# Perceiver block on one core: order of maxima, values and products, and of the tail's PSUM banks

## The diff under test

- `load_key_rows` takes one pair of heads and loads its three blocks together, once both halves of the key are there; there is one semaphore per pair, and the maxima of a pair wait for its own.
- In the order of uses two value blocks instead of four come ahead of the spread of maxima; the other uses are spread among the maxima, the first `F` with them.
- The values of batch 1 are computed in the prologue and no longer in step 0.
- The products of key tiles t-2 and t-1 are issued together in odd steps (t-1 alone in step 1), those of tiles 11 and 12 at the end; P has four buffers instead of three, counted over all batches.
- In the tail W_O reads `combT` in place, so VectorE's copy `fetch` is gone; `project` stands before the turn `Z3`; the uses of the four banks follow a table, `TBANKS`, with one wait each.

```diff
@@ key_side_order
-    early, after = 4, 4
+    early, after = 2, 4
     last = k[-after:]
-    return v[:early] + [("F",)] + spread(v[early:] + k[:-after], maxima) + last[:2] + [("M",)] + last[2:]
+    others = v[early:early + 2] + [("F",)] + v[early + 2:] + k[:-after]
+    return v[:early] + spread(others, maxima) + last[:2] + [("M",)] + last[2:]
@@ load_key_rows
-def load_key_rows(sp, keys, par, o, low):
-    for p in range(4 * o, 4 * o + 4):
-        r = 32 * (p % 4)
-        for blk in ((2,) if low else (0, 1)):
-            src = keys.Kl if low else keys.Kh
-            sp.dma_start(keys.KS[par][32 * blk:32 * blk + 32, p, 0:NKEY],
-                         src[r:r + 32, o, 0:NKEY]).then_inc(keys.ks_full[o][par], 16)
+def load_key_rows(sp, keys, par, p):
+    r = 32 * (p % 4)
+    for blk, src in ((0, keys.Kh), (1, keys.Kh), (2, keys.Kl)):
+        sp.dma_start(keys.KS[par][32 * blk:32 * blk + 32, p, 0:NKEY],
+                     src[r:r + 32, p // 4, 0:NKEY]).then_inc(keys.ks_full[p], 16)
@@ load_rows (the same in the setup block)
                         sp.wait_ge(k_high, q.total(COUNT["K"], NG * (o + 1)))
-                        load_key_rows(sp, keys, q.par, o, False)
                         sp.wait_ge(out_ring["K"], q.total(COUNT["K"], NG * (o + 1)))
-                        load_key_rows(sp, keys, q.par, o, True)
+                        for p in range(4 * o, 4 * o + 4):
+                            load_key_rows(sp, keys, q.par, p)
@@ attention_block
-        PR = [sb(f"PR{i}", [P, NPAIR * P], F32) for i in range(3)]
+        PR = [sb(f"PR{i}", [P, NPAIR * P], F32) for i in range(4)]
         def p_buf(b, t):
-            return (t + b.par) % 3
+            return (b.n * KT + t) % 4
@@ key_use of scalar
-                    if kind not in "KV" or q.back == 0:
+                    if kind not in "KV" or (kind == "V" and q.back == 1):
                         return
...
-                    if kind == "K":
+                    if kind == "K" or q.back == 0:
                         q = r
...
-                            act.wait_ge(ks_full[o][1 - q.par], 16 * 12 * (q.half + q.par))
+                            for p in range(4 * o, 4 * o + 4):
+                                act.wait_ge(ks_full[p], 16 * 3 * q.n)
@@ key_use of tensor
-                    if (kind == "K" and r is None) or (kind == "F" and q.back < 2) or (kind in "KV" and q.back == 0):
+                    if ((kind == "K" and (r is None or q.back == 0)) or (kind == "F" and q.back < 2)
+                            or (kind == "V" and q.back == 1)):
                         return
...
-                    if kind == "K":
+                    if kind == "K" or (kind == "V" and q.back == 0):
                         q = r
...
-                        if p % 4 == 0 and g == 0:
-                            pe.wait_ge(ks_full[p // 4][q.par], 16 * 12 * (q.half + 1))
+                        if g == 0:
+                            pe.wait_ge(ks_full[p], 16 * 3 * (q.n + 1))
+                        if p == 0 and g == 0:
                             pe.wait_ge(qs_full[q.n % 3], 16 * QS_LOADS * (q.n // 3 + 1))
@@ step of tensor
-                        if t >= 1:
-                            products(b, t - 1)
+                        if t % 2:
+                            for before in range(max(t - 2, 0), t):
+                                products(b, before)
...
-                    products(b, KT - 1)
+                    for before in (KT - 2, KT - 1):
+                        products(b, before)
@@ tail
+TBANKS = {
+    3: [("O", 0), ("X", 1), ("CR", 0), ("CK", 3)],
+    1: [("Z1", 0), ("Y", 0), ("CK", 1), ("Z3", 0), ("FC", 2)],
+    2: [("X", 0), ("Z2", 0), ("CK", 2), ("FC", 0), ("FC", 3)],
+    0: [("X", 2), ("CK", 0), ("CV", 0), ("FC", 1), ("FP", 0)],
+}
...
-                def fetch(s, g):
-                    dve.tensor_copy(cb[s][:], combT[:, :, bass.ds((NS * g + s) * GTOK, GTOK)]).then_inc(cb_in[s], 1)
...
-                    by_tokens(s, g, "O", cb[s], wo, NC)
+                    by_tokens(s, g, "O", combT, wo, NC, at=(NS * g + s) * GTOK)
@@ pair of tensor
-                    after = not (isinstance(gx, int) and gx == 0)
-                    channel_keys(y, gy, lambda: turn_in(x, gx, after))
-                    keys(x, gx, after)
+                    channel_keys(y, gy, lambda: turn_in(x, gx))
+                    keys(x, gx)
                     channel_values(y, gy)
                     values(x, gx)
+                    if more:
+                        project(y, gy + 1)
                     turn(y, gy, "Z3", NLN * gy + 3)
                     feed_in(y, gy)
-                    if more:
-                        project(y, gy + 1, True)
                     turn_back(x, gx)
```

More of the change, by code:

```diff
@@ L108, in previous_in_slot @@
         absent = ((kind == "K" and batch == q.n and not with_k) or (kind == "F" and batch < 2)
-                  or (kind in "KV" and batch == 0))
+                  or (kind == "K" and batch == 0) or (kind == "V" and batch == 1))
         if not absent:
-            first = {"K": -1, "F": 2}.get(kind, 0)
+            first = -1 if kind == "K" or (kind == "V" and batch == 0) else 2 if kind == "F" else 0
             return kind, (batch - first) * COUNT[kind] + j + 1
@@ L285, in perceiver_kernel @@
                         k_high=st2.enter_context(nc.semaphore("k_high")),
-                        ks_full=[pair2(f"ks_full{o}") for o in range(NC)], qs_full=[st2.enter_context(nc.semaphore(f"qs_full{i}")) for i in range(3)],
+                        ks_full=[st2.enter_context(nc.semaphore(f"ks_full{p}")) for p in range(NPAIR)], qs_full=[st2.enter_context(nc.semaphore(f"qs_full{i}")) for i in range(3)],
                         rows_set=st2.enter_context(nc.semaphore("rows_set")), k_rows_set=pair2("k_rows_set"))
@@ L356, in _ @@
                     sp.wait_ge(k_high, NG * (o + 1))
-                    load_key_rows(sp, keys, 0, o, False)
                     sp.wait_ge(out_ring["K"], NG * (o + 1))
-                    load_key_rows(sp, keys, 0, o, True)
+                    for p in range(4 * o, 4 * o + 4):
+                        load_key_rows(sp, keys, 0, p)
                 for o in range(NC):
@@ L457, in keep_high @@
                     if g == 0 and i >= nk:
-                        act.wait_ge(keys.ks_full[o][0], 16 * 12)
+                        for p in range(4 * o, 4 * o + 4):
+                            act.wait_ge(keys.ks_full[p], 16 * 3)
                     high_keys(act, keys.Kh, ps_t[i % 4], bk_c, o, g).then_inc(k_high, 1)
@@ L602, in p_buf @@
         def p_buf(b, t):
-            return (t + b.par) % 3
+            return (b.n * KT + t) % 4
         def p_before(b, t):
-            if t >= 3:
-                return t - 3, 0
-            return max(s for s in range(KT) if (s + 1 - b.par) % 3 == (t + b.par) % 3), 1
+            tile = b.n * KT + t - 4
+            return divmod(tile, KT) if tile >= 0 else None
         with nc.Block() as block:
@@ L702, in key_use @@
                     kind, a, j = NUMBERED[n]
-                    if kind not in "KV" or q.back == 0:
+                    if kind not in "KV" or (kind == "V" and q.back == 1):
                         return
                     if kind == "K":
-                        if r is None:
+                        if r is None or q.back == 0:
                             return
                     bank = ring[ring_slot(q, n)]
-                    if kind == "K":
+                    if kind == "K" or q.back == 0:
                         q = r
@@ L726, in step @@
                     for t in range(KT):
-                        s, before = p_before(b, t)
-                        if b.back >= before:
-                            act.wait_ge(pv_done, (b.n - before) * KT + s + 1)
+                        before = p_before(b, t)
+                        if before is not None:
+                            n, s = before
+                            act.wait_ge(pv_done, n * KT + s + 1)
                         m = rows(t)
@@ L1062 @@
 TCOUNT = {k: sum(u[0] == k for u in TUSES) for k in TKINDS}
+TBANKS = {
[4 rows of a table added]
+}
 def tail_bank(kind, j):
-    return TUSES.index((kind, j)) % TRING
+    return next(k for k, uses in TBANKS.items() if (kind, j) in uses)
 def tail_before(kind, j):
-    n = TUSES.index((kind, j)) - TRING
-    return TUSES[n] if n >= 0 else None
+    uses = TBANKS[tail_bank(kind, j)]
+    n = uses.index((kind, j))
+    return uses[n - 1], n == 0
 def tail_block(nc, w, out, ident, xN, combT, wfc, wfp, wo, cols):
@@ L1109, in tail_block @@
         top, sT, lT, pT, aT, mT = (both(n, [P, NC, GTOK]) for n in ("top", "sT", "lT", "pT", "aT", "mT"))
-        cb = kT
         rw = lT
@@ L1125, in tail_block @@
         preset = sem("preset")
-        cb_in, y_out, again = sems("cb_in"), sems("y_out"), sems("again")
+        y_out, again = sems("y_out"), sems("again")
         ln_stat, ln_aggr, ln_eps, ln_rstd, ln_out = (
@@ L1525, in entry @@
```

(30 more changed lines are left out.)

## What the kernel has to compute

```python
x = x + xattn(layernorm(x), ctx, ctx, W_Q, b_Q, ...)   # softmax(q k / 4) v, then @ W_O + b_O
x = x + attn(layernorm(x), ...)                        # time mix: k, v, sigmoid(r), a running wkv; then channel mix
x = x + ffn(layernorm(x), ...)                         # ternary weights and a low-rank term, relu squared, projection
...
def xattn(Q, K, V, ...):
    q, k, v = split_heads(Q @ W_Q + b_Q), split_heads(K @ W_K + b_K), split_heads(V @ W_V + b_V)
    weights = softmax(einsum('bhqd,bhkd->bhqk', q, k) / 4)
    return einsum('bhqk,bhkd->bhqd', weights, v) ... @ W_O + b_O
```

## The kernel as it stood

| | us |
|---|---|
| median of 3 runs | 1756.23 |
| profiled execution, its own time | 1760.09 |
| its span in the trace | 1757.9 |
| TensorE (PE) busy | 1611.8 (92%) |
| VectorE (DVE) busy | 1126.1 (64%) |
| ScalarE (ACT) busy | 972.5 (55%) |
| GpSimd (POOL) busy | 286.4 (16%) |

### Profiler output for the unedited kernel

The page is one execution under the profiler, slowest core; times in us unless marked ns, Lnnn a source line. Parts: engine busy times, 40 slices in busy tenths (PEclk is TensorE's granted clock), DMA queues, the critical chain, the costliest instruction groups (busy, mean ns, idle before and its releaser), DMA issues. The chain is left out here.

```text
span 1757.9 us, 53914 instructions
## 1 busy us (share of the span) xinstructions
PE 1611.8 (92%) x23612; PEld 1158.1 (66%) x23612; DVE 1126.1 (64%) x2204; ACT 972.5 (55%) x1713; POOL 286.4 (16%) x231
## 2 busy tenths in 40 slices
PE   5899999999999999999999999999974688888887
PEld 3367666666766666677666667766653577777766
DVE  5655666666566666655666666566675677777871
ACT  3366666666666666666666666666533344444442
POOL 3531112211111221111112111111001011111100
PEclk9899999999999999999999999999976799999999
DMA  6434444333444443344444334443312000000000
GB/s 201 135 99 115 119 108 131 105 98 103 115 114 117 107 129 98 99 114 116 115 105 135 98 98 111 113 116 72 83 34 72 0 7 7 7 7 7 5 3 12
DMA packets 84249, 150.67 MB, mean 86 GB/s; under 512 B 41744, under 2 KB 50208, under 8 KB 84016
## 3 DMA queue, kind: packets, MB, share of 16 engines
q1 hardware_dynamic: 82896, 146.65, 31.4%
q10 hardware_dynamic: 1120, 0.59, 0.1%
HBM read 64.29 MB, written 4.19 MB: 39 GB/s over the span
## 5 line engine op out<-in xcount | busy, mean ns | idle before, releaser
L781 DVE TENSOR_REDUCE mx<-ring 128x1 f32<-128x512 f32 x768 | 477.8, 681 | 73.0 <-PE ring L925 73.0
L734 ACT ACTIVATE PR<-sc 128x512 f32<-128x512 f32 (+1 forms) x832 | 451.4, 596 | 105.4 <-PE sc L953 105.1
L673 POOL TENSOR_TENSOR cTl<-ctx_w,cTh 128x1024 f16<-128x1024 f32 x120 | 198.8, 1657 | 911.8 <-ACT cTh L699 905.6
L969 PE MATMUL out_ps<-PR,V 128*32 128x64 f32 x13312 | 285.3, 223 | 3.1
L969 PEld LDWEIGHTS out_ps<-PR,V 128*32 128x32 f32 x13312 | 213.0, 110 | 112.7 <-issue 88.4
L925 PE MATMUL ring<-KS,QS 96*128 96x512 f16 x768 | 250.8, 388 | 11.3 <-DVE mx L781 6.8
L192 DVE SCALAR_TENSOR_TENSOR Kl<-ring,bk_c,Kh 128x512 f16<-128x512 f32 x240 | 152.1, 634 | 166.2 <-ACT Kh L187 166.1
L953 PE MATMUL sc<-QS,KS 128*128 128x128 f16 (+1 forms) x3328 | 256.2, 220 | 1.2 <-DVE QS L804 0.9
L953 PEld LDWEIGHTS sc<-QS,KS 128*128 128x128 f16 (+1 forms) x3328 | 218.2, 99 | 55.2 <-issue 2.0
L187 ACT ACTIVATE Kh<-ring,bk_c 128x512 f16<-128x512 f32 x240 | 142.8, 595 | 197.4 <-PE ring L165 195.0
L180 PE MATMUL ring<-wvh,cTh 128*128 128x256 f16 x806 | 221.1, 274 | 0.0
(11 more groups left out here) (193 smaller groups left out, 1852.9 us busy)
## 6 DMA issues: line engine op xcount, KB each, us to landing
ctx_w<-in_ctx_T SPq DMA_DIRECT2D x32, 1601.0 KB, 7.0
KS<-Kh SPq DMA_DIRECT2D x512, 100.1 KB, 2.2
KS<-Kl SPq DMA_DIRECT2D x256, 100.1 KB, 2.2
QS<-q_rows SPq DMA_DIRECT2D x192, 16.0 KB, 1.9
xN<-in_x SPq DMA_DIRECT2D x4, 512.0 KB, 10.8
out_dram<-res SPq DMA_DIRECT2D x8, 256.0 KB, 2.1
q_rows<-qh SPq DMA_DIRECT2D x2, 512.0 KB, 2.6
q_rows<-ql SPq DMA_DIRECT2D x2, 512.0 KB, 3.1
```

Source lines behind the costliest of these rows:

```text
L673: pool.tensor_tensor(cTl[n % 2][:, :, w], ctxT[n % 2][:, :, w], cTh[n % 2][:, :, w], ALU.subtract).then_inc(ctx_split, 1)
L734: act.activation(PR[p_buf(b, t)][0:m, 512 * (j % 2):512 * (j % 2) + 512], sc[j % SC][0:m, :], ACT.Exp).then_inc(exped, 1)
L781: dve.tensor_reduce(mx[:, p, g:g + 1], bank[:, :], AX.X, ALU.max).then_inc(out_ring["B"], 1)
L969: last = pe.matmul(out_ps[32 * j:32 * j + 32, e, o, :], with_ones(b.par, t, h, r), PR[p_buf(b, t)][0:r, TQ * h:TQ * h + TQ], start=(t == 0 ...
```

## On the chip

Change in run time: -2.8%.

The kernel after takes 1706.85 us, the median of 4 runs (1706.62 to 1708.18), against 1755.51 us before: a ratio of 0.9722 (95% interval 0.9705 to 0.9739), some 49 us less. The profiled execution took 1708.18 us with a span of 1706.4 us, 51.5 us under the 1757.9 us of the trace before.

What follows compares the result with a forecast made beforehand. TensorE was taken to set the pace up to 1300 us, busy for 394.88 of 400 us between 400 and 800 us. Savings of 28 + 6 + 3 + 6 = 43 us gave 1713 us, range 1694 to 1736.

Steps and rivals of the forecast that it cites:

- the pairing: Products in full steps: 192 fewer blocks over 32 batches at 0.10 to 0.19 us each, 28 us saved.
- the order of uses, the semaphores and the P buffers: Full steps: earlier maxima and a smoother ring, with TensorE only about 5 us idle in 400; 3 us saved.
- the values of batch 1: Moved from step 0 into the prologue's waits: some 10 us saved, first maximum delayed by 4 us, net 6 us.
- the tail: Projection moved into TensorE's 33.5 us wait for normalized rows, and eight VectorE copies fewer: 6 us saved.
- The way to the other side: In 31 steps, earlier maxima wait over 1.5 us each for key rows, ending at 1760 us; chance of slower 0.03.

## Afterwards

### Why the prediction was right in its time, and which steps of it failed

The prediction of 1713 us stood 6 us from the measured 1706.85 us, in part by luck. Its sum was 28 us for the pairing, 3 us for the order of uses, the semaphores and the P buffers, 6 us for the values of batch 1 and 6 us for the tail. Between the two traces, which lie 51.5 us apart, the first two together gave 38.3 us and not 31, the third 4.7 us, the tail 3.0 us, and 5.5 us came in a stretch that has no term. Two terms too high, by 4.3 us together, stood against 12.8 us that were missing.

The main cause is the pair of two changes in the full steps: the products of two key tiles in one block, and an order of uses that leaves VectorE and ScalarE room for it. Steps 1 to 30 gave 38.3 us of the 51.5 us between the traces; a full step fell from 38.64 to 37.36 us. With the pairing alone, put into the kernel before, the kernel took 1758.64 us against 1756.77 us, a ratio of 1.0006 (0.9994 to 1.0019). With the pairs taken apart in the kernel after it took 1728.0 us, with the old order of uses alone put back 1740.5 us, against 1706.85 us. The fourth P buffer was in all of these and was not tried alone.

**The pairing, forecast at 28 us.** The mechanism was right: 0.10 us lost on entering a block of 32-column tiles and some more on leaving. Its two factors were off in opposite ways: 192 blocks fewer, where it is 160, since tiles 11 and 12 were already adjacent, and 0.15 us for one, where the timelines show 0.23 us. The full saving would be 160 x 0.23 = 37 us; taken away in its place the pairing is worth 21 us, 0.74 us a step for 5 blocks. With both tiles of a pair issued in the same step, but apart, the 5 blocks cost 1.10 us a step. The failed step is the silent one: that what the switches free is all kept. In the old order, in the mean of the steps, none of it was: TensorE's waits at the ring (the four PSUM banks that values, keys and maxima share) were 21.4 us instead of 7.4 us between 400 and 1200 us, 11.9 us of them behind VectorE's work on the low half of the keys. In the new order it kept part. Its weight loads for products waited 24.4 us for ScalarE's exponentials there, with the pairs apart 15.5 us, and with three tiles in a block 8.9 us; that last version took 1678.2 us, so about 29 us more lay in the same direction.

**Order of uses, semaphores and P buffers, forecast at 3 us.** This failed most. The step was that TensorE had only 5 us of idle in 400 us, so that no more was to be had. A busy share of 98.7% is no bound: the ends of matmuls are modelled and cover short waits. The order alone is worth 34 us with the pairs (1740.5 to 1706.85 us). Without the pairs, order, semaphores and the fourth P buffer together take full steps from 38.64 to 38.10 us, 0.54 x 30 = 16 us. The Trainium skill, page "Perfetto Trace Analysis", section "Tensor Engine Instruction (MATMUL, LD_WEIGHTS)", says that TensorE's end times are estimated and not observed. The traces agree in so far as the busy time does not follow the pace: the kernel with pairs apart shows 397.76 of 400 us busy, the kernel after 395.42 us, and the first is the slower one by 0.74 us a step.

**The way to the other side, that early maxima wait for the key rows.** It was the right danger, and the semaphore per pair is what averts it. With the wait for all four pairs of a half put back, the kernel took 1888.9 us: 3.7 us of waiting a step, and 2.3 us more, which the lower clock behind the wait accounts for.

**The values of batch 1, forecast at 6 us.** Nearly so: the first of VectorE's copies of QS, which mark the steps, comes 4.1 us later and step 0 is 8.8 us shorter, net 4.7 us. With the pairs apart, and the same prologue, it was 3.0 us later and 8.8 us shorter, net 5.8 us.

**The tail, forecast at 6 us.** It gave 3.0 us (431.1 to 428.1 us), and not by the step that was argued, the projection moved into TensorE's wait for the normalized rows. That step overlooked that the projection already stood in a wait, the one for VectorE's result of the time mix, `lT`. In some 315 us of the tail the first wait fell from 33.5 to 23.0 us and the second rose from 1.8 to 16.7 us. The six projections also take 11.3 us and not 9: each is eight recorded matmuls, and 40 of these took 9.4 us. What shortened the tail is mostly its start. In both kernels the tail's first addition of x waits for the first projection:

```profile
1330.82 0.69 DVE L1374 TENSOR_TENSOR x<-tps,xN 128x512 f32<-128x512 f32 x1 [3.19 <-PE tps L1602]
```

in the kernel before, 4.06 us into the tail, and in the kernel after, 2.04 us in:

```profile
1280.32 0.69 DVE L1384 TENSOR_TENSOR x<-tps,xN 128x512 f32<-128x512 f32 x1 [3.00 <-PE tps L1609]
```

That is 2.0 of the 3.0 us, since the first copy by VectorE is gone and the tail's first matmuls start earlier at full clock. From ScalarE's first copy of the tail's keys, `kT<-tps`, to the eighth the loop takes 331.5 us before (1344.6 to 1676.1 us) and 330.7 us after (1294.0 to 1624.7 us): moving the projection in six places, with the other seven copies gone, gained 0.8 us. Most likely VectorE's chain sets the pace there; no run tested it.

**Not foreseen: 5.5 us before the tail.** From the last copy of QS (batch 31) to the tail the trace before takes 48.4 us and the one after 42.9 us. Before, TensorE comes out of a wait for the ternary weights at 1300.80 us and runs at half speed for 17.5 us; after, for about 6 us. In the kernel before with the pairing and the fourth P buffer this stretch took 42.8 us, with pairs taken apart 43.1 us, with the old order 43.0 us. So neither the pairing nor the order is needed for it. The fourth P buffer, which all the shorter ones have and the kernel before has not, is not excluded. The length of the wait is not the reason, as it was 7.8 us both before and with pairs apart. What brings the clock back early or late stays open.

### What to carry to other kernels

Count how often TensorE changes between whole-array and 32-column matmuls, and gather the latter: here each change in and out cost 0.23 us in the timelines. But what this frees goes at once into the next wait, so the order of the other work must be moved with it: alone it gained nothing, with the new order it gained 21 us. Before work is moved into a wait, look whether it already fills another one: in the tail the wait only changed its place. Where the engine looks 99% busy, compare the time of a step by a marker that runs once per step, and not the idle time.

### What the runs showed of the hardware

A change of the array's arrangement costs 0.10 us ahead of the block and 0.13 us behind it at full clock, for one block whatever its length: 32 products took 0.58 us to the next start, 64 took 1.03 us, and 96, in the kernel with three tiles in a block, 1.48 us, so 32 more cost 0.45 us each time:

```profile
641.66 1.55 PE L972 MATMUL out_ps<-PR,V 128*32 128x64 f32 x96
643.14 0.39 PE L928 MATMUL ring<-KS,QS 96*128 96x512 f16 x1
```

The arrangement costs this, rather than the change of number type, though the products are float32 among float16 matmuls. Two float32 matmuls on the whole array stand between float16 ones in each step of the kernel after:

```profile
656.59 0.38 PE L928 MATMUL ring<-KS,QS 96*128 96x512 f16 x1
656.81 0.38 PE L981 MATMUL ring<-s_sel,spread 128*128 128x128 f32 x2
657.03 0.38 PE L928 MATMUL ring<-KS,QS 96*128 96x512 f16 x1
```

They start 0.22 us behind a 512-column matmul, which is what such a matmul takes here among its like, and the next one starts 0.22 us later, 0.11 us for each of the two: no gap on either side.

A short wait for a DMA cost more than itself. With TensorE waiting 3.7 us per step for key rows, the step grew by 6.0 us: behind one such wait the granted clock was 0.51 for 6 us, and its mean from 400 to 1200 us was 0.94. In the kernel after, with no such wait, it was 1.00.
